# A decoder layer whose first layer norm moves from the activations into the weights

## The chip, the core and the metric

The kernel runs on one core of one Trainium2 chip. The metric is the device time of one execution in microseconds; of several runs the median counts. TensorE, VectorE, ScalarE, GpSimd (POOL in the profile; VectorE is DVE, ScalarE is ACT) and SyncE (SP) run their own instruction streams and wait for each other by semaphores. SyncE only issues DMAs here.

## The reference

A pre-norm decoder layer on x (32 batches of 128 tokens, 512 features), cut to what matters here:

```python
def _layernorm(x, axis=-1, eps=1e-05):
    m = jnp.mean(x, axis=axis, keepdims=True)
    v = jnp.var(x, axis=axis, keepdims=True)
    return (x - m) / jnp.sqrt(v + eps)
...
        q = _rope(proj(Wq, bq))
        k = _rope(proj(Wk, bk))
        v = proj(Wv, bv)
...
    x = x + _L0_attn_ref(_layernorm(x, axis=-1), L0_attn_Wq, ...)
    x = x + _L0_xattn_ref(_layernorm(x, axis=-1), ctx_2048, ...)
    x = x + _L0_ffn_ref(_layernorm(x, axis=-1), ...)
```

The first line is causal self-attention with 16 heads of 32 and rotary positions; `proj` is a product with a 512x512 matrix plus a bias. The second is cross-attention to a context, with queries and output rounded to int8 steps. The third routes each token to 8 of 64 experts. All is fp32.

## The kernel before

**Stages.** A set-up loads and splits the weights; then 32 tiles (one batch each, 128 tokens on the partitions) go through attention and routing; then 64 experts work on the rows that were scattered to them in device memory (`routed`).

**The tile steps.** The work on a tile is spread over six steps, and each engine runs `body(cur)` for cur = 1 to 37, unrolled up to 6, a loop from 7 to 32, unrolled again after that. In `body(cur)` an engine works on up to six tiles: the self-attention projections of tile cur-1, the scores and the rest of self-attention of cur-2, the first half of cross-attention of cur-3, its second half of cur-4, routing of cur-5. The order of the calls in each `body` is written by hand, one list per engine (TensorE L753, ScalarE L1103, VectorE L1513, GpSimd L1765, SyncE L403), and an engine that waits holds up all that is behind it in its list.

**The path of x before.** SyncE loads tile cur's x (`load_x`, L390, 256 KB) once the normed tile before has been made. VectorE takes mean and variance (`self_statistics`, L1461), GpSimd raises the variance to the power -0.5 (`self_power`, L1745), and in the next step VectorE refines that (`self_rsqrt`, L1353) and writes `xn = (x - mean) * factor` (`self_normed`, L1417). TensorE turns xn by four transposes (`turn_x`, L569), ScalarE copies the result as its high part, rounded to float32r (`x_hi`, L1039), VectorE subtracts that from the turned tile for the low part (`x_lo`, L1493). Weights are split in the same way, so a projection is three sets of products: high by high, high by low, low by high (`project`, L492). `queries_a` to `values_c` do these for tile cur-1 into the banks 4, 5 and 6.

**What follows the products.** VectorE's `rotate_pairs` (L1289) multiplies queries and keys in PSUM by sine and cosine in three passes, adds the rotated bias (`turned_bias`, L1305) and sums both (L1307). ScalarE copies the values out of PSUM (`copy_values`, L994). TensorE turns keys and queries (`turn_keys`, `turn_queries`) and forms the scores (`self_scores`, L589); `positions` (L555) stands between the two turns and counts the places of a routed tile for VectorE's `find_slots` (L1465). GpSimd then issues eight indirect DMAs (`scatter`, L1749), one per choice of the router. ScalarE's `copy_quantised_x` (L1048) reads bank 5, which `keys_a` (L617) overwrites, and so `keys_a` waits for it.

**GpSimd's list.** The context's high and low part (`ctx_hi`, `ctx_lo`, L1720 and L1730), two bias sums, the token numbers (`number_tokens`, L1734), three powers, the scatters.

**Set-up.** SyncE loads the matrices of 1 MB each into four staging tiles (`stage_weights`, L351); ScalarE copies each as its high part (L1170), VectorE subtracts for the low part (`weights_lo`, L1598). On SyncE the list is: x of tile 1, four matrices, constants, `body(2)` with x of tile 2, the biases, four more matrices, then the fill of `routed` in four quarters of 5 MB, two of them in `body(3)` and one in `body(4)`. On VectorE: `body(1)`, four low parts, `body(2)`, the biases, two low parts, two quantised matrices. The scatters start at cur = 6.

Of the kernel before, what the change touches and what calls it, by code (L numbers as in the profile page):

```python
# [38 lines left out]
B = 32  # L39
# [63 lines left out]
def layer(nc, x, ctxT_in, qT_w, kT_w, vT_w, oT_w, xkT_w, xvT_w, xq_w, xp_w, biases, vb, xkb, xvb, ob, xbq, xbp, routerT,  # L103
# [10 lines left out]
    with st:  # L114
# [129 lines left out]
        s_x_in, s_x_res, s_ctx = sem("x_in_loaded"), sem("x_res_loaded"), sem("ctx_loaded")  # L244
        s_x2_stored, s_scatter, s_filled = sem("x2_stored"), sem("rows_scattered"), sem("routed_filled")
# [7 lines left out]
        p_xT, p_qT, p_kT, p_xkT = sem("pe_xT"), sem("pe_qT"), sem("pe_kT"), sem("pe_xkT")  # L253
# [9 lines left out]
        a_xT, a_aT = sem("act_xT"), sem("act_attT")  # L263
# [9 lines left out]
        d_xT, d_rope = sem("dve_xT"), sem("dve_rope")  # L273
# [7 lines left out]
        g_cT = sem("pool_ctxT")  # L281
# [65 lines left out]
        def _(sp):  # L347
# [55 lines left out]
            def body(cur, quarters=()):  # L403
                if has(cur - 5):
                    store_x2(cur - 5)
                if has(cur):
                    load_x(cur)
                if has(cur - 2):
# [71 lines left out]
        def _(pe):  # L480
# [88 lines left out]
            def turn_x(m):  # L569
                if isinstance(m, int):  # L570
                    reached(pe, d_ln["self"], m, 7, 7)
                turn(1, xn, p_xT)

# [87 lines left out]
            def queries_c(m):  # L661
                if isinstance(m, int):
                    reached(pe, d_xT, m, 1, 1)
                project(4, xT_hi, xT_lo, "q", 2, False, True).then_inc(p_q, 1)
# [88 lines left out]
            def body(cur):  # L753
# [6 lines left out]
                if has(cur - 1):  # L760
                    turn_x(cur - 1)
# [115 lines left out]

            pe.wait_ge(s_ident, 16)
            body(1)
            pe.wait_ge(s_lo_dve, 3)  # L880
            pe.wait_ge(s_init, N_INIT)
            body(2)
# [75 lines left out]
        def _(act):  # L958
# [79 lines left out]

            def x_hi(m):  # L1039
                if isinstance(m, int):  # L1040
                    reached(act, p_xT, m, 1, 1)
                copy(flat(xT_hi), bank[:, 1, :], a_xT)
# [60 lines left out]
            def body(cur):  # L1103
# [32 lines left out]
                if has(cur - 1):  # L1136
                    x_hi(cur - 1)
# [30 lines left out]
            for n, (name, _) in enumerate(weights_in):  # L1168
                act.wait_ge(s_wload[n % 4], 16 * (n // 4 + 1))
# [62 lines left out]
        def _(dve):  # L1232
            def norm_start(kind, src, m):
# [3 lines left out]
                until(dve, s, nth(m, 7, 1))  # L1237
                apart(dve)
                dve.bn_aggr(c["mv"], c["stats"]).then_inc(s, 1)
                until(dve, s, nth(m, 7, 2))  # L1240
                dve.tensor_scalar(c["v"], c["mv"][:, 1:2], LN_EPS, None, ALU.add).then_inc(s, 1)  # L1241

            def norm_scale(kind, m):
# [3 lines left out]
                until(dve, s, nth(m, 7, 4))  # L1247
                dve.tensor_scalar(c["u"], c["t"], -0.5, 1.5, ALU.mult, ALU.add).then_inc(s, 1)
                until(dve, s, nth(m, 7, 5))
# [39 lines left out]
            def rotate_pairs(b, m):  # L1289
# [127 lines left out]
            def self_normed(m):  # L1417
                if isinstance(m, int):
                    reached(dve, d_ln["self"], m, 7, 6)
                norm_apply("self", x_in[:, :], xn[:, :])  # L1420

# [4 lines left out]
            def rotate(m):  # L1426
                if isinstance(m, int):
                    reached(dve, p_k, m, 3, 3)
                rotate_pairs(4, m)
# [63 lines left out]
            def x_lo(m):  # L1493
                reached(dve, a_xT, m, 1, 1)
                low_part(xT_lo, 1, xT_hi, d_xT)

# [16 lines left out]
            def body(cur):  # L1513
                if has(cur - 1):
                    self_rsqrt(cur - 1)
# [28 lines left out]
                if has(cur - 1):  # L1544
                    self_normed(cur - 1)
# [16 lines left out]
                if has(cur):  # L1562
                    self_statistics(cur)
# [14 lines left out]
                if has(cur - 1):  # L1578
                    x_lo(cur - 1)
# [23 lines left out]

            body(1)
            weights_lo(0)
            weights_lo(1)
# [108 lines left out]
        def _(pool):  # L1715
# [24 lines left out]

            def cross_power(m):
# [3 lines left out]
            def self_power(m):  # L1745
                reached(pool, d_ln["self"], m, 7, 3)
# [18 lines left out]
            def body(cur):  # L1765
# [6 lines left out]
                if has(cur - 5):  # L1772
                    number_tokens(cur - 5)
                if has(cur - 3):
                    cross_power(cur - 3)
                if has(cur):
                    self_power(cur)
# [7 lines left out]
            pool.memset(half[:, :], -0.5).then_inc(s_init, 1)  # L1785
            pool.memset(empty_row[:, :], 0.0).then_inc(s_init2, 1)
# [4 lines left out]
            pool.memset(ones_f[:, :], 1.0).then_inc(s_init, 1)  # L1791
            pool.memset(chosen_before[:, :], 0.0).then_inc(s_init, 1)

            body(1)
            pool.wait_ge(s_ident, 16)
# [4 lines left out]
            body(2)  # L1800
# [79 lines left out]
```

## Time and profile before

| | us |
|---|---|
| median of 3 runs | 1781.96 (1777.73 to 1785.57) |
| profiled execution | 1785.05 |
| its span, from the first to the last instruction | 1783.2 |
| mean granted TensorE clock | 0.90 of full speed |
| busy in the span: TensorE, VectorE, ScalarE, GpSimd | 1491, 1165, 968, 673 |

The profile is that of one execution. The set-up takes the first 55 us, the tile steps go to about 1380 us, the experts take the rest. Busy time is given by engine; PE is TensorE's products, PEld its weight loads. A wait is shown with the time that the engine was idle and with what released it: "[3.50 <-ACT xq8T L960]" means idle for 3.50 us until the instruction of line 960 that writes xq8T on ScalarE. "remote" stands where the profile found no instruction that fits.

### The profile page before, as it was taken

The page shows a single profiled execution, that of the slowest core. Times are in us where ns is not written, and L with a number is a line of the kernel's source. Part 1 is how long each engine was busy: PE and PEld are TensorE (multiplying, and loading weights), DVE is VectorE, ACT ScalarE, POOL GpSimd, SP SyncE. Part 2 cuts the span into 40 slices and gives each one's busy share as a digit, 9 for nine tenths or more (in the row PEclk, how much of TensorE's full clock was granted, in tenths as well). Part 3 has the DMA queues.
Part 4 walks back from the last instruction along what each step waited for, and adds up shares of the span by engine and source line. Part 5 has one row for each costly group of instructions (what it writes and reads, how often), then busy time and mean ns, then how long its engine had stood idle before and what let it go on. Part 6 is the DMA issues. An engine that isn't in the chain of part 4 may idle for free.

```text
span 1783.2 us, 35603 instructions
## 1 busy us (share of the span) xinstructions
PE 1491.1 (84%) x10963; PEld 1114.3 (62%) x10996; DVE 1164.9 (65%) x3111; ACT 968.1 (54%) x3345; POOL 673.3 (38%) x654
## 2 busy tenths in 40 slices
PE   3799888888888888998888888888973888888895
PEld 2577666666666666766666666666652555655563
DVE  5678777767776777876777677777772444444453
ACT  2477666665666666765666666666662333333342
POOL 0014333333333343333333334333353254445465
PEclk9799999999888899988888888898895899999998
DMA  8832222222110001000000010100039799999964
GB/s 297 331 143 90 95 89 82 92 101 77 44 34 28 30 24 35 30 24 24 24 24 24 24 28 25 31 28 24 19 91 352 204 286 269 276 251 291 277 127 50
DMA packets 159738, 195.81 MB, mean 110 GB/s; under 512 B 39541, under 2 KB 121845, under 8 KB 159680
## 3 DMA queue, kind: packets, MB, share of 16 engines
q1 hardware_dynamic: 120768, 157.27, 26.9%
q0 software_dynamic: 38912, 37.87, 10.5%
q8 instruction: 24, 0.39, 0.1%
q14 instruction: 34, 0.28, 0.0%
HBM read 127.60 MB, written 130.29 MB: 145 GB/s over the span
## 4 chain that ended last, share of the span: by engine, by line
DVE 25%; PE 22%; DMA 20%; issue 14%; another core or an unknown queue 12%; ACT 5%; DVEq 1%; POOL 0%; SPq 0%; POOLq 0%
DMA out<-x,slots 18%; PE bank L502 11%; PE bank L508 4%; ACT probs L966 3%; DVE small L1236 3%; PE bank L527 2%; DVE xn L1255 2%; DVE small L1269 2%; DVE wide_a L1305 2%; PE bank L484 2%; DVE small L1259 1%; DVE x L1311 1%; DVE wide_b L1479 1%; DVE x L1436 1%
## 5 line engine op out<-in xcount | busy, mean ns | idle before, releaser
L966 ACT ACTIVATE probs<-bank,small 128x128 f32<-128x128 f32 x1024 | 365.0, 385 | 124.2 <-DVE small L1269 123.4
L1718 POOL TENSOR_TENSOR small<-small,half 128x1 f32<-128x1 f32 x96 | 54.4, 567 | 736.2 <-DVE small L1241 734.7
L1753 POOL DMA_INDIRECT routed<-row,slots x248 | 253.1, 1021 | 133.3 <-issue 73.6
L1822 POOL DMA_INDIRECT out<-x,slots x128 | 199.1, 1555 | 201.5 <-DMA out<-x,slots 149.6
L1269 DVE TENSOR_REDUCE small<-bank 128x4 f32<-128x512 f32 x256 | 166.7, 682 | 101.3 <-remote 88.6
L966 ACT ACTIVATION_READ_ACCUMULATOR probs<-bank,small 128x1 f32 x1024 | 230.4, 225 | 0.0
L960 ACT ACTIVATE probsT<-bank 128x512 f32<-128x512 f32 x256 | 144.3, 612 | 84.0 <-PE bank L527 82.7
L527 PE MATMUL bank<-idf,probs 128*128 128x128 f32 x1024 | 160.5, 294 | 3.7 <-ACT probs L966 3.7
L527 PEld LDWEIGHTS bank<-idf,probs 128*128 128x128 f32 x1024 | 130.6, 152 | 34.7 <-issue 5.7
L502 PE MATMUL bank<-w_q_hi,xT_hi 128*128 128x512 f32 x128 | 82.6, 645 | 65.5 <-DVE xatt L1285 49.7
L1673 DVE TENSOR_SCALAR slots<-pairs 128x1 uint32<-128x1 f32 x128 | 13.7, 148 | 183.2 <-DMA out<-x,slots 170.7
L502 PE MATMUL bank<-w_k_hi,xT_hi 128*128 128x512 f32 x128 | 70.0, 547 | 60.6 <-ACT xq8T L960 60.0
L1311 DVE SCALAR_TENSOR_TENSOR x<-bank,small,xp_row 128x512 f32<-128x512 f32 x32 | 24.0, 751 | 129.2 <-PE bank L508 122.6
L1199 ACT ACTIVATE xn<-bank 128x192 f32<-128x192 f32 x64 | 21.3, 333 | 150.5 <-PE bank L906 135.9
L906 PE MATMUL bank<-w_gate_up,x_res 128*128 128x384 f32 x256 | 96.6, 524 | 0.0
L906 PE MATMUL bank<-w_gate_up,x_in 128*128 128x384 f32 x256 | 93.2, 509 | 0.5 <-issue 0.5
L1278 DVE TENSOR_TENSOR probs<-probs,small 128x512 f32<-128x512 f32 x128 | 89.8, 702 | 4.4
L502 PEld LDWEIGHTS bank<-w_q_hi,xT_hi 128*128 128x128 f32 x128 | 35.5, 277 | 90.5 <-DVE xatt L1285 55.0
L502 PEld LDWEIGHTS bank<-w_k_hi,xT_hi 128*128 128x128 f32 x128 | 30.7, 240 | 81.0 <-ACT xq8T L960 75.3
L960 ACT ACTIVATE xq8T<-bank 128x512 bf16<-128x512 bf16 x32 | 19.2, 599 | 114.4 <-remote 112.8
L906 PEld LDWEIGHTS bank<-w_gate_up,x_res 128*128 128x128 f32 x256 | 50.0, 206 | 29.2 <-issue 6.7
L906 PEld LDWEIGHTS bank<-w_gate_up,x_in 128*128 128x128 f32 x256 | 48.5, 200 | 29.5 <-issue 6.0
(242 smaller groups left out, 4023.0 us busy)
## 6 DMA issues: line engine op xcount, KB each, us to landing
w_gate_up<-in_w_gate SPq DMA_DIRECT2D x128, 192.0 KB
w_gate_up<-in_w_up SPq DMA_DIRECT2D x128, 192.0 KB
w_down<-in_w_down SPq DMA_DIRECT2D x128, 192.0 KB
routed<-empty_row SPq DMA_DIRECT2D x4, 5120.0 KB, 22.0
x_in<-in_x SPq DMA_DIRECT2D x32, 256.0 KB, 2.6
ctx_sb<-in_ctxT_in SPq DMA_DIRECT2D x32, 256.0 KB, 3.0
x_res<-in_x SPq DMA_DIRECT2D x32, 256.0 KB, 2.6
out<-x SPq DMA_DIRECT2D x32, 256.0 KB
```

The lines of the kernel that those rows point to most:

```text
L502: done = pe.matmul(bank[:, b, :], lhsT, rhs, start=first and k == 0, stop=last and k == len(steps) - 1)
L508: last = pe.matmul(bank[:, b, :], src[:, t, :], w[:, t, :], start=(t == 0), stop=(t == KT - 1))
L527: last = pe.transpose(bank[:, b, j * P:(j + 1) * P], probs[:, g, j * P:(j + 1) * P], idf[:, :])
L906: last = pe.matmul(bank[:, 2 + k % 2, 0:2 * F], rowsT[k % 2][:, t * P:(t + 1) * P], w_gu[k][:, :, t, :], start=(t == 0), stop=(t == KT - 1))
L960: act.activation(dst, src, ACT.Copy).then_inc(done, 1)
L966: last = act.activation(probs[:, g, j * P:(j + 1) * P], bank[:, b, j * P:(j + 1) * P], ACT.Exp, bias=negated[:, h:h + 1], **({"accum_out": ...
L1236: dve.bn_stats(c["stats"], src).then_inc(s, 1)
L1269: dve.tensor_reduce(negated[:, g * GH:(g + 1) * GH], bank[:, b, :].rearrange("p (j k) -> p j k", j=GH), AX_X, ALU.max, negate=True).then_i ...
L1278: dve.tensor_tensor(heads, heads, own.unsqueeze(2).to_broadcast([P, GH, P]), ALU.mult).then_inc(d_norm, 1)
L1718: pool.tensor_tensor(c["r0"], c["v"], half[:, :], ALU.pow).then_inc(g_pow[kind], 1)
L1753: pool.indirect_dma_start(routed, bass.IndirectOffsetOnAxis(ap=slots_of(m)[:, k:k + 1], axis=0), row_of(m)[:, :], None, bounds_check=SLOTS ...
L1822: pool.indirect_dma_start(out.rearrange("b p (h c) -> (b p h) c", h=2), bass.IndirectOffsetOnAxis(ap=place_of[k % 2][:, half_:half_ + 1], ...
```

## The change

x is loaded twice, once as it is, once turned (features on the partitions, `xT_in`, laid out by the host). GpSimd takes high and low part of the raw turned tile. In the set-up TensorE sums the columns of the query, key and value weights by a product with ones, and VectorE takes a 512th of that from them, in place, before they are split: a product of x with such a weight is one of x minus its mean. The row's factor is applied behind the products: in the last pass of the rope, and in the copy of the values. Gone are `self_normed`, `turn_x`, `x_hi` and `x_lo`. Statistics and factor move by one step: `self_statistics` and `self_power` now work on tile cur-1 in `body(cur)`, `self_rsqrt` on cur-2; the layer norm of the first kind counts 6 steps instead of 7.

```diff
             def load_x(m):
-                reached(sp, d_ln["self"], m - 1, 7, 7)
+                reached(sp, d_ln["self"], m - 1, 6, 1)
                 sp.dma_start(x_in[:, :], x[tile(m)]).then_inc(s_x_in, 16)
+            def load_turned_x(m):
+                reached(sp, g_xT, m - 1, 2, 2)
+                sp.dma_start(xn[:, :], xT_in[tile(m)]).then_inc(s_xT, 16)
...
             def queries_a(m):
-                reached(pe, a_xT, m, 1, 1)
+                reached(pe, g_xT, m, 2, 1)
...
+            pe.wait_ge(s_init, 2)
+            for n, b in enumerate((2, 3, 6)):
+                pe.wait_ge(s_wload[n], 16)
+                for t in range(KT):
+                    last = pe.matmul(bank[:, b, :], ones_f[:, :], STAGE[n][:, t, :], start=(t == 0), stop=(t == KT - 1))
+                last.then_inc(p_mean, 1)
...
             def copy_values(m):
...
-                copy(v_sb[:, :], bank[:, 6, :], e_v)
+                reached(act, d_ln["self"], m, 6, 6)
+                act.activation(v_sb[:, :], bank[:, 6, :], ACT.Copy, scale=ln["self"]["r"]).then_inc(e_v, 1)
...
-                act.wait_ge(s_wload[n % 4], 16 * (n // 4 + 1))
+                if n < 3:
+                    act.wait_ge(d_centred, n + 1)
...
-                until(dve, d_rope, nth(m, 5, 2))
-                dve.tensor_tensor(rot, rot, turned_bias[:, :], ALU.add).then_inc(d_rope, 1)
+                until(dve, d_rope, nth(m, 5, 3))
+                dve.tensor_tensor(rot, rot, roped[:, :], ALU.add).then_inc(d_rope, 1)
                 until(dve, d_rope, nth(m, 5, 4))
-                dve.tensor_tensor(roped[:, :], roped[:, :], rot, ALU.add).then_inc(d_rope, 1)
+                dve.scalar_tensor_tensor(out=roped[:, :], in0=rot, scalar=ln["self"]["r"], in1=turned_bias[:, :],
+                                         op0=ALU.mult, op1=ALU.add).then_inc(d_rope, 1)
...
             def self_rsqrt(m):
                 reached(dve, g_pow["self"], m, 1, 1)
+                reached(dve, e_v, m - 1, 1, 1)
                 norm_scale("self", m)
...
+            def centre(n, b):
+                dve.wait_ge(p_mean, n + 1)
+                dve.scalar_tensor_tensor(out=STAGE[n][:, :, :], in0=bank[:, b, :].unsqueeze(1).to_broadcast([P, KT, D]),
+                                         scalar=-1.0 / D, in1=STAGE[n][:, :, :],
+                                         op0=ALU.mult, op1=ALU.add).then_inc(d_centred, 1)
             body(1)
+            centre(0, 2)
+            centre(1, 3)
             weights_lo(0)
+            centre(2, 6)
             weights_lo(1)
...
+            def turned_x_hi(m):
+                reached(pool, s_xT, m, 16, 16)
+                reached(pool, p_v, m - 1, 3, 3)
+                apart(pool)
+                pool.tensor_copy(flat(xT_hi), xn[:, :]).then_inc(g_xT, 1)
+            def turned_x_lo(m):
+                reached(pool, g_xT, m, 2, 1)
+                pool.tensor_tensor(flat(xT_lo), xn[:, :], flat(xT_hi).bitcast(F32), ALU.subtract).then_inc(g_xT, 1)
```

On SyncE `load_turned_x(cur)` comes right behind `load_x(cur)`. On GpSimd the two new passes stand behind `number_tokens(cur - 5)` and ahead of `cross_power(cur - 3)`; those of tile 1 run in the set-up behind `body(1)`. `queries_c` waits for the second of them.

## Rows read from the trace of the kernel before

**Rows 1.** The page, busy time by engine, us and share of the span.

```profile
PE 1491.1 (84%) x10963; PEld 1114.3 (62%) x10996; DVE 1164.9 (65%) x3111; ACT 968.1 (54%) x3345; POOL 673.3 (38%) x654
```

**Rows 2.** Waits: engine, line, releaser, us in total, times, longest us.

```profile
ACT xq8T L960 <- remote: 112.8, 27, 4.4
```

**Rows 3.** Timeline of PE: start us, us, line, operation, [idle before <-releaser].

```profile
643.21 0.40 PE L489 MATMUL bank<-idb,xq 128*128 128x128 bf16 x4
```

**Rows 4.** Timeline of ACT, the same step.

```profile
651.34 0.60 ACT L960 ACTIVATE xq8T<-bank 128x512 bf16<-128x512 bf16 x1 [4.28 <-remote]
```

**Rows 5.** Timeline of POOL, the same step: first and last of eight scatters.

```profile
639.71 1.10 POOL L1753 DMA_INDIRECT routed<-row,slots  x1 [1.38 <-DVE chosen_before L1351]
...
649.03 0.97 POOL L1753 DMA_INDIRECT routed<-row,slots  x1 [0.31 <-issue]
```

**Rows 6.** Timeline of PE: the first key product of seven steps.

```profile
202.15 0.79 PE L502 MATMUL bank<-w_k_hi,xT_hi 128*128 128x512 f32 x1 [3.50 <-ACT xq8T L960]
...
242.78 0.80 PE L502 MATMUL bank<-w_k_hi,xT_hi 128*128 128x512 f32 x1 [2.72 <-ACT xq8T L960]
...
651.99 0.79 PE L502 MATMUL bank<-w_k_hi,xT_hi 128*128 128x512 f32 x1 [2.75 <-ACT xq8T L960]
...
692.90 0.79 PE L502 MATMUL bank<-w_k_hi,xT_hi 128*128 128x512 f32 x1 [2.73 <-ACT xq8T L960]
...
728.18 0.40 PE L502 MATMUL bank<-w_k_hi,xT_hi 128*128 128x512 f32 x1
...
770.95 0.80 PE L502 MATMUL bank<-w_k_hi,xT_hi 128*128 128x512 f32 x1 [1.86 <-ACT xq8T L960]
...
812.19 0.80 PE L502 MATMUL bank<-w_k_hi,xT_hi 128*128 128x512 f32 x1 [1.90 <-ACT xq8T L960]
```

**Rows 7.** Timeline of DVE and PE, 667 to 680 us.

```profile
667.42 0.73 DVE L1255 TENSOR_SCALAR xn<-x_in,small 128x512 f32<-128x512 f32 x1
...
671.00 1.21 DVE L1305 TENSOR_TENSOR wide_a<-wide_a,turned_bias 128x1024 f32<-128x1024 f32 x1
...
678.15 0.19 PE L546 MATMUL bank<-chosen_before,ones_b 128*128 128x64 bf16 x1
...
678.58 0.21 DVE L1340 SCALAR_TENSOR_TENSOR router<-bank,router 128x64 f32<-128x64 f32 x1
```

**Rows 8.** Windows: start:end, length, busy by engine (x), granted clock, DMA share, GB/s.

```profile
202.15:209.15 7.00, 6.78 (x25) 4.87 (x27) 3.59 (x8) 5.00 (x22) 0.00 (x0) 0.65 0.00 0
...
770.95:777.95 7.00, 6.78 (x22) 4.72 (x24) 4.16 (x11) 4.45 (x19) 0.00 (x0) 0.56 0.00 0
```

**Rows 9.** Timeline of POOL, 667 to 676 us.

```profile
667.83 1.48 POOL L1732 TENSOR_TENSOR cT_lo<-ctx_sb,cT_hi 128x512 fp32r<-128x512 f32 x1
669.28 0.39 POOL L1739 TENSOR_SCALAR row<-row 128x64 f32<-128x64 f32 x1
675.36 0.57 POOL L1718 TENSOR_TENSOR small<-small,half 128x1 f32<-128x1 f32 x1 [5.69 <-DVE small L1241]
```

**Rows 10.** Timeline of DVE: one of L1278's 128, beside GpSimd's L1732.

```profile
101.19 1.56 DVE L1278 TENSOR_TENSOR probs<-probs,small 128x512 f32<-128x512 f32 x1
```

**Rows 11.** Timeline of the set-up.

```profile
8.37 1.91 ACT L1170 ACTIVATE w_q_hi<-probs 128x2048 fp32r<-128x2048 f32 x1 [6.35 <-DMA probs<-in_qT_w]
...
18.54 2.29 DVE L1601 TENSOR_TENSOR w_xk_lo<-wide_b,w_xk_hi 128x2048 fp32r<-128x2048 f32 x1 [0.53 <-ACT w_xk_hi L1170]
...
23.33 0.43 SPq L353 DMA_DIRECT2D probs<-in_xvT_w  x1
...
29.09 0.63 PE L502 MATMUL bank<-w_q_hi,xT_hi 128*128 128x512 f32 x1
...
53.40 2.02 PE L874 MATMUL bank<-xn,ones_f 128*128 128x128 f32 x8
```

**Rows 12.** Timeline of the steps 3 and 4.

```profile
63.35 1.06 PE L484 MATMUL bank<-idf,xn 128*128 128x128 f32 x4
...
90.80 0.69 DVE L1236 BATCH_NORM_STATS2 small<-x_in 128x6 f32<-128x512 f32 x1 [3.22 <-DMA x_in<-in_x]
```

More of the change, by code:

```diff
@@ L100, in apart, with layer @@
     eng.nop(nofuse=True)
-def layer(nc, x, ctxT_in, qT_w, kT_w, vT_w, oT_w, xkT_w, xvT_w, xq_w, xp_w, biases, vb, xkb, xvb, ob, xbq, xbp, routerT,
+def layer(nc, x, xT_in, ctxT_in, qT_w, kT_w, vT_w, oT_w, xkT_w, xvT_w, xq_w, xp_w, biases, vb, xkb, xvb, ob, xbq, xbp, routerT,
           w_gate, w_up, w_down, cos_t, sin_t, ident_f, causal, prior, slot0, out):
@@ L272, in layer @@
         d_ln = {k: sem(f"dve_ln_{k}") for k in ln}
-        d_xT, d_rope = sem("dve_xT"), sem("dve_rope")
+        LN_STEPS = {"self": 6, "cross": 7, "ffn": 7}
+        d_rope = sem("dve_rope")
+        d_centred = sem("weights_centred")
         d_max, d_norm, d_xmax = sem("dve_max"), sem("dve_normed_probs"), sem("dve_xmax")
@@ L407, in body @@
                     load_x(cur)
+                if has(cur):
+                    load_turned_x(cur)
                 if has(cur - 2):
@@ L876, in turn_quantised_weights @@
                 last.then_inc(s_wT, 1)
+            pe.wait_ge(s_init, 2)
[4 more added lines that the diff above has]
+                last.then_inc(p_mean, 1)
+            body(1)
             pe.wait_ge(s_ident, 16)
-            body(1)
             pe.wait_ge(s_lo_dve, 3)
+            body(2)
             pe.wait_ge(s_init, N_INIT)
-            body(2)
             turn_quantised_weights()
@@ L1037, in copy_cross_keysT @@
                 last.then_inc(e_xkT, 1)
[L1039 to L1042, printed above, removed]
             def exp_1(m):
@@ L1415, in cross_max_3 @@
                 group_max(1, 3, xnegmax, d_xmax)
[L1417 to L1420, printed above, removed]
             def att_lo(m):
@@ L1513, in body @@
             def body(cur):
-                if has(cur - 1):
-                    self_rsqrt(cur - 1)
+                if has(cur - 2):
+                    self_rsqrt(cur - 2)
                 if has(cur - 5):
@@ L1543, in body @@
                     cross_max_3(cur - 4)
-                if has(cur - 1):
-                    self_normed(cur - 1)
                 if has(cur - 3):
@@ L1561, in body @@
                     shares(cur - 5)
-                if has(cur):
-                    self_statistics(cur)
+                if has(cur - 1):
+                    self_statistics(cur - 1)
                 if has(cur - 5):
@@ L1577, in body @@
                     cross_average(cur - 4)
-                if has(cur - 1):
-                    x_lo(cur - 1)
                 if has(cur - 2):
@@ L1763, in bias_residual, with body @@
                 pool.tensor_tensor(x_res[:, :], x_res[:, :], att_bias[:, :], ALU.add).then_inc(g_res, 1)
-            def body(cur):
+            def body(cur, split=True):
                 if has(cur - 3):
@@ L1773, in body @@
                     number_tokens(cur - 5)
+                if has(cur - 1) and split:
+                    turned_x_hi(cur - 1)
+                if has(cur - 1) and split:
+                    turned_x_lo(cur - 1)
                 if has(cur - 3):
                     cross_power(cur - 3)
-                if has(cur):
-                    self_power(cur)
+                if has(cur - 1):
+                    self_power(cur - 1)
                 if has(cur - 5):
@@ L1790, in _ @@
             pool.memset(ones_b[:, :], 1.0).then_inc(s_init, 1)
-            pool.memset(ones_f[:, :], 1.0).then_inc(s_init, 1)
             pool.memset(chosen_before[:, :], 0.0).then_inc(s_init, 1)
             body(1)
+            turned_x_hi(1)
+            turned_x_lo(1)
             pool.wait_ge(s_ident, 16)
@@ L1798, in _ @@
                 pool.tensor_copy(dst, src).then_inc(s_init, 1)
-            body(2)
+            body(2, split=False)
             pool.iota(row[:, D:ROW:2], pattern=[[0, E]], base=-P, channel_multiplier=1,
@@ L1860 @@
     arrays = {
-        "x": a["x"], "ctxT_in": a["ctx_2048"].transpose(0, 2, 1),
+        "x": a["x"],
+        "xT_in": a["x"].transpose(0, 2, 1).reshape(B, KT, P, P).transpose(0, 2, 1, 3).reshape(B, P, D),
+        "ctxT_in": a["ctx_2048"].transpose(0, 2, 1),
         "qT_w": a["L0_attn_Wq"].T, "kT_w": a["L0_attn_Wk"].T, "vT_w": a["L0_attn_Wv"].T, "oT_w": a["L0_attn_Wo"].T[by_place],
```

36 lines of the change are left out of this document (15 added, 21 removed).

## The prediction

> **What bounds the kernel now.** I read the page first: TensorE has 84% of the span, no other engine over 65% [rows 1], so TensorE looks like the bound. The waits speak against that: 27 times, 112.8 us together, ScalarE sits idle before it copies the quantised query tile, and the releaser is one that the profile can't name ("remote") [rows 2]. One step's timeline shows what happens. TensorE turns that tile at 643.21 [rows 3]; ScalarE gets to read it at 651.34 [rows 4], 8 us later. Between them, from 639.71 to 650.0, GpSimd issues the eight scatters of a routed tile [rows 5]. TensorE's events reach the other engines late while these are issued; that is what the rows show, the cause they don't. The copy frees the bank of the key projection, which starts at 651.99. Once, at 728.18, the keys started without a wait, 35.28 us after those before [rows 6]: in that step GpSimd had paused after its first scatter.
>
> So the path of a step is: keys up to the cross output (TensorE), second sum to slots (VectorE), scatters (GpSimd), copy (ScalarE), keys. On TensorE the work from the keys to the token positions has no gap either; its last product for the positions ends at 678.34, and VectorE takes them up at 678.58 [rows 7]. That is 0.24 us of slack: VectorE and TensorE both set the time of the slots.
>
> Then the clock. TensorE idles ahead of the keys (2.75 us in the row of 651.99), and the keys start at the lower level, 1.2 GHz. Over the 7 us from their start the mean granted clock is 0.65 in one step and 0.56 in another [rows 8], that is 4.9 and 6.2 us at 1.2 GHz. These two steps last 40.63 and 41.24 us; one in the regular run of them (651.99 to 692.90) lasts 40.91 [rows 6]. The other 1.3 us at half speed cost 0.65 us, and the two steps differ by 0.61. I read this as a lock: a step that begins early spends more of its keys at 1.2 GHz and is longer, one that begins late is shorter, and both go back to the same 40.9. So **what a step saves, the half-clock stretch takes back**, as long as that can grow, and what a step loses it gives, up to half of its 4.9 to 6.2 us.
>
> **The change in the loop, part by part.** *Four transposes of x gone (TensorE).* About 0.44 us at full clock, behind the positions and ahead of the scores, whose events the scatters hold anyway: nothing. Without that cover it would be 0.44 x 32 = 14 us. *The copy of the high part (ScalarE) and x_lo (VectorE) gone, 0.6 us each.* Both lie where these engines wait for the held events: nothing; late next is still the quantised copy. *self_normed gone (VectorE).* 0.73 us [rows 7], of which 0.08 overlap with the next instruction, on the path: -0.65. *The rope.* Its sum waits for the third product instead of the second: +0.1, the overlap that it loses. The last pass gets a second operation and a factor: +0.1 at most, +0.07 taken, as no row shows this form at this size. *Two passes new on GpSimd.* By the context's rows 1.48 us for the subtraction, and less for the copy [rows 9]. They wait for the value products of the tile before, which end as GpSimd comes free at 669.67; its next task starts at 675.36, so some 2.1 us go into a gap of 5.7. But they run beside the rope's sum (1.21 us from 671.00), which reads two SBUF tiles. Where such an instruction of 0.69 us ran beside a GpSimd subtraction it took 1.56 [rows 10], +0.87. The lower end is nothing, if the sum gets ahead of the subtraction. I take +0.5, between them.
> Sum on the path: -0.65 + 0.17 + 0.5 = 0.0 us a step; bounds -0.24 (more the positions don't let through) and +0.4. Both are within what the lock was seen to take: **0 in the 27 steps with held events**.
> The Trainium skill (SBUF — State Buffer, "Who interferes with whom") is harder here: a VectorE instruction with two SBUF inputs and a GpSimd instruction that reads SBUF shut each other out for the whole instruction. By that rule the row's 1.56 is a wait and not a slower pass, and a rope that comes second would make this sum about +1.0 a step instead of 0.0.
>
> *Waits and queues.* On SP the x load now goes behind this step's x statistics, ten microseconds later than behind self_normed, and the turned tile behind GpSimd's subtraction; context and residual queue behind both. Four loads of 256 KB thus start close together just ahead of the scatters. They are read 25 to 40 us later: covered; if they weren't, GpSimd's context copy would be late first. The factor's chain on VectorE waits for the value copy of the tile before, half a step old; the scaled value copy and the rope wait for a factor made at the start of the body: nothing. The other load's bytes (8 MB in all) meet idle DMA engines in the loop.
>
> **Set-up.** This lies outside the lock, and work is added to it. *Column sums (TensorE).* 12 fp32 products of 512 columns. Four of 128 columns took 2.02 us, with the last one's end, at 1.2 GHz [rows 11], some 1.7 us from start to start; a matrix is four times as wide: 6.8 us at 1.2 GHz, 3.4 at 2.4. The query weights land at 8.3, with the turned tile loaded ahead of them at about 9.0. The first projections of the kernel before, TensorE's first work, are still slow at 29.09 (0.63 us a matmul, where 0.40 is the full clock) [rows 11], 6 us after its start; so I take the first sums at 1.2 GHz and the others at 2.4: ready at 15.9, 19.3 and 22.7.
> *Centring (VectorE).* A pass over 2048 elements is 2.29 us [rows 11]; three of about 2.35. Before, VectorE had its fourth low part done at 20.83. After, from the second sums (19.3, less 0.4 as the clock may rise earlier), two centrings and four low parts stand in a row: 2 x 2.35 + 4 x 2.29 = 13.9, done at 32.8: +12.0. Tile 2's x load and behind it on SP the biases and the next weights (issued at 23.33 before) now wait for tile 1's statistics, which VectorE makes only then, so all that follows is later by the same, and 0.5 us more for the extra tile's bytes: **+12.5 us**; bounds +8.5 (all sums at 2.4 GHz) and +18 (all at 1.2 GHz).
>
> **First steps, before the lock.** Step 3: the turn of x stands straight ahead of the scores, 0.9 us without its overlap, at 1.2 GHz [rows 12], self_normed ahead of the rope: -1.1. Step 4: VectorE waits 3.22 us for an x that is loaded behind the fill of the routed table [rows 12], and TensorE behind VectorE; that statistics now read an x loaded ahead of the fill: -3.2. Steps 5 and 6: -0.5 together. Sum -4.8.
>
> **Sum:** +12.5 - 4.8 + 0 = +7.7 us. The profiled execution took 1785.05 us (span 1783.2), so 1792.8 for one like it; the median of the runs, 1781.96, is 3.1 lower, and against it I forecast **1790**.
>
> **Rivals.**
> *The sums stay at half clock (slower).* If TensorE's clock rises late, or it pauses between matrices, the third sums come near 29.6, the fourth low part near 38.8, and set-up is +18, the whole +13: 1795. It decides where the second sums come later than 21 us. For it: the 0.63 at 29.09. Against: the sums are one unbroken stretch. 0.13.
> *The rope waits out the subtraction, and no lock takes it (slower).* -0.65 + 0.17 + 1.48 = +1.0 in 32 steps: +32 more, 1822. It decides if GpSimd starts its subtraction before the rope's sum and 40.9 is no fixed length. Against it are the lengths that go back to 40.9. 0.06. The rule of the Trainium skill named above (SBUF — State Buffer) would give this wait.
> *The saving carries through (faster).* No lock, or it slips: -0.24 to -0.48 in 27 steps, -6 to -13: 1777 to 1784. For it: a half-clock stretch longer than 6.2 us isn't in the rows. 0.12.
> *The scores escape the scatters (faster).* TensorE comes to them 0.44 us earlier. If their events then get through, steps are like that at 728.18: the three steps from 692.90 to 812.19 took 119.3 us against 122.7 for three regular ones, 3.4 less; 27 times is 92: 1698, or part of it. Against: in the regular step the tile is released 1.3 us after the last scatter, so it goes by the scatters, not by the scores. 0.11.
> That the change doesn't do what it says I see no room for: fewer engines touch x, and both SBUF tiles are filled as before.
>
> **Numbers.** The forecast has 0.58, the rivals the chances above. The range, 1766 to 1800, takes in the bounds of the set-up and leaves out the second rival and escaped scores, 0.17. A measurement here can tell 0.5%, 8.9 us, from no change. Slower by more: both slower rivals and a third of the forecast's own spread, 0.38. Faster by more: escaped scores and over half of the carried saving, 0.18. Same: 0.44.
>
> **What would show it.** Right: keys 40.9 us apart in the loop and "remote" waits as before; the fourth low part near 33 and the first keys of step 3 some 11 us later; no wait of VectorE for x in step 4; the rope's sum longer than 1.21 us. Wrong: steps that hold another length; the quantised copy less than 10 us behind the first scatter; GpSimd's rsqrt later than VectorE asks for it; a low part in the set-up before 28 or after 38.

## The result and the profile after

The changed kernel takes **1789.29 us** (median of 13 runs, 1782.86 to 1795.21) against 1780.63 us (13 runs, 1772.30 to 1788.62) for the kernel before on the same chip: ratio **1.0048, 95% interval 1.0030 to 1.0066**. That is 8.7 us: small, but the interval does not reach 1. Medians here take in all runs of a kernel; ratios leave out single runs more than 1.5% above its fastest. The profiled execution took 1788.26 us, its span 1786.3.

The page, busy time by engine, which answers to [rows 1]. TensorE lost 104 instructions and 33 us, ScalarE and VectorE lost work too, VectorE's busy time grew all the same, and GpSimd took over 64 instructions and 81 us:

```profile
PE 1458.0 (82%) x10859; PEld 1084.6 (61%) x10892; DVE 1171.5 (66%) x3050; ACT 951.4 (53%) x3313; POOL 754.8 (42%) x718
```

Waits (us in total, times, longest). The first answers to [rows 2] and has not moved:

```profile
ACT xq8T L968 <- remote: 112.9, 27, 5.0
```

The set-up, to lay beside [rows 11]: timelines of TensorE (the column sums), VectorE (the first centring, the fourth low part, the bias rows) and SP (tile 2's load, the next weight).

```profile
9.31 5.24 PE L884 MATMUL bank<-probs,ones_f 128*128 128x512 f32 x8 [9.31 <-DMA probs<-in_qT_w]
14.39 3.60 PE L884 MATMUL bank<-probsT,ones_f 128*128 128x512 f32 x8
17.83 3.60 PE L884 MATMUL bank<-wide_a,ones_f 128*128 128x512 f32 x8
...
14.59 2.29 DVE L1601 SCALAR_TENSOR_TENSOR probs<-bank,probs 128x2048 f32<-128x2048 f32 x1 [14.59 <-PE bank L884]
...
29.04 2.28 DVE L1596 TENSOR_TENSOR w_xk_lo<-wide_b,w_xk_hi 128x2048 fp32r<-128x2048 f32 x1
...
40.11 0.69 DVE L1621 TENSOR_TENSOR turned_bias<-x,cos_sb 128x512 f32<-128x512 f32 x1 [7.71 <-DMA x<-in_biases]
...
31.95 0.33 SPq L396 DMA_DIRECT2D x_in<-in_x  x1
...
33.74 0.43 SPq L357 DMA_DIRECT2D probs<-in_xvT_w  x1
```

The sums are ready at 14.6, 18.0 and 21.4 us. The fourth low part ends at 31.3 (20.8 before) and the next weight is issued at 33.74 (23.33 before), 10.5 and 10.4 us later. VectorE idles 7.71 us (3.51 before) for bias rows that stand on SP behind tile 2's load.

The regular steps, the rows that answer to [rows 6]: first key products of six steps.

```profile
251.91 0.80 PE L512 MATMUL bank<-w_k_hi,xT_hi 128*128 128x512 f32 x1 [4.23 <-ACT xq8T L968]
...
292.15 0.79 PE L512 MATMUL bank<-w_k_hi,xT_hi 128*128 128x512 f32 x1 [2.63 <-ACT xq8T L968]
...
332.79 0.80 PE L512 MATMUL bank<-w_k_hi,xT_hi 128*128 128x512 f32 x1 [2.80 <-ACT xq8T L968]
...
455.35 0.80 PE L512 MATMUL bank<-w_k_hi,xT_hi 128*128 128x512 f32 x1 [3.50 <-ACT xq8T L968]
...
660.16 0.79 PE L512 MATMUL bank<-w_k_hi,xT_hi 128*128 128x512 f32 x1 [2.78 <-ACT xq8T L968]
...
701.11 0.76 PE L512 MATMUL bank<-w_k_hi,xT_hi 128*128 128x512 f32 x1
```

Steps of 40.24 and 40.64 us grow to 40.95 (660.16 to 701.11). Against the kernel before the keys are 9.1 us late at 251.91 and 8.2 late at 660.16 and 701.11: through the regular steps the loop adds nothing. Only the step before the last tile's keys differs for good, 37.93 us against 40.61, so these (1268.06 against 1262.62) are 5.4 us late. Yet the work in a step did grow. Three timelines: VectorE from the second sum to the slots in the kernel before, the same in the changed one, and GpSimd's subtraction beside that:

```profile
660.75 0.75 DVE L1311 SCALAR_TENSOR_TENSOR x<-bank,small,xp_row 128x512 f32<-128x512 f32 x1 [4.44 <-PE bank L508]
...
679.62 0.18 DVE L1351 TENSOR_TENSOR chosen_before<-chosen_before,chosen 128x64 bf16<-128x64 bf16 x1
```

```profile
668.30 0.75 DVE L1317 SCALAR_TENSOR_TENSOR x<-bank,small,xp_row 128x512 f32<-128x512 f32 x1 [4.37 <-PE bank L518]
...
677.99 1.37 DVE L1310 TENSOR_TENSOR wide_a<-wide_a,roped 128x1024 f32<-128x1024 f32 x1
679.40 2.18 DVE L1312 SCALAR_TENSOR_TENSOR roped<-wide_a,small,turned_bias 128x1024 f32<-128x1024 f32 x1
...
687.74 0.18 DVE L1357 TENSOR_TENSOR chosen_before<-chosen_before,chosen 128x64 bf16<-128x64 bf16 x1
```

```profile
678.37 2.13 POOL L1753 TENSOR_TENSOR xT_lo<-xn,xT_hi 128x512 fp32r<-128x512 f32 x1
```

From the second sum to the end of the slots it was 19.05 us and is 19.62, **+0.57 a step**, although a pass of 0.65 us is gone. The collision that the prediction priced at 0.5 us on the rope's sum is 0.16 there, but 0.9 on the rope's last pass, which takes 2.18 us; an undisturbed one takes 1.28 (below). The order of the ends tells how: the sum ends at 679.36, GpSimd's pass at 680.50, the last pass at 681.58. GpSimd's pass, 1.28 us long where the rope is not beside it (five passes, below), ends 1.14 behind the sum; VectorE's last pass, 1.28 alone, ends 1.08 behind GpSimd's. So within some 0.2 us they take turns.

What gave the 0.57 back lies ahead of the second sum: from the keys' start to it (651.99 to 660.75, and 660.16 to 668.30) it was 8.76 us and is 8.14. That is the clock. Windows over the 7 us from the keys' start (length, busy by engine, granted clock, DMA share, GB/s), first the kernel before, then the changed one, the same step:

```profile
651.99:658.99 7.00, 6.78 (x23) 4.90 (x25) 4.15 (x11) 4.68 (x20) 0.00 (x0) 0.60 0.00 0
```

```profile
660.16:667.16 7.00, 6.78 (x28) 4.98 (x30) 3.67 (x9) 5.30 (x24) 0.00 (x0) 0.70 0.00 0
```

A mean of 0.60 is 5.6 us at 1.2 GHz, 0.70 is 4.2: 1.4 us less at half speed, worth 0.7 us beside the 0.62 that were saved.

### The profile page after: what moved, and what is told of

Read it like the earlier page. It is cut to its first block, busy times and chain, and to the rows that moved or that the text cites. A ratio compares the mean times of both kernels' runs of the same rounds, so it can differ in the third digit from the quotient of the medians.

```text
span 1786.3 us, 35602 instructions
## 1 busy us (share of the span) xinstructions
PE 1458.0 (82%) x10859; PEld 1084.6 (61%) x10892; DVE 1171.5 (66%) x3050; ACT 951.4 (53%) x3313; POOL 754.8 (42%) x718
## 3 DMA queue, kind: packets, MB, share of 16 engines
q0 software_dynamic: 38912, 37.87, 10.4%
## 4 chain that ended last, share of the span: by engine, by line
DVE 26%; PE 19%; DMA 18%; issue 15%; another core or an unknown queue 11%; ACT 5%; DVEq 1%; POOL 0%; SPq 0%; POOLq 0%
DMA out<-x,slots 18%; PE bank L512 9%; PE bank L518 4%; ACT probs L974 3%; DVE small L1241 3%; DVE small L1274 3%; PE bank L537 2%; DVE wide_a L1310 2%; DVE roped L1307 2%; PE bank L494 1%; DVE x L1317 1%; DVE attT_lo L1271 1%; DVE wide_a L1301 1%; DVE wide_a L1304 1%
## 5 line engine op out<-in xcount | busy, mean ns | idle before, releaser
L512 PE MATMUL bank<-w_q_hi,xT_hi 128*128 128x512 f32 x128 | 63.7, 498 | 69.1 <-DVE xatt L1290 31.7
L512 PEld LDWEIGHTS bank<-w_q_hi,xT_hi 128*128 128x128 f32 x128 | 28.0, 219 | 91.7 <-DVE xatt L1290 35.7
L968 ACT ACTIVATE xq8T<-bank 128x512 bf16<-128x512 bf16 x32 | 19.2, 599 | 114.5 <-remote 112.9
L1753 POOL TENSOR_TENSOR xT_lo<-xn,xT_hi 128x512 fp32r<-128x512 f32 x32 | 66.5, 2080 | 2.7
```

What stands on the lines that cost most here:

```text
L512: done = pe.matmul(bank[:, b, :], lhsT, rhs, start=first and k == 0, stop=last and k == len(steps) - 1)
L968: act.activation(dst, src, ACT.Copy).then_inc(done, 1)
L1753: pool.tensor_tensor(flat(xT_lo), xn[:, :], flat(xT_hi).bitcast(F32), ALU.subtract).then_inc(g_xT, 1)
```

## The experiments

Ratios are to the kernel before on the same chip. That matters here: the kernel before itself took 1781 to 1785 us in three sets of runs, and 1687 and 1692 us in two sets on another chip. The first four kernels ran on a chip of the first kind, the next seven on the other, the last on the first kind again.

**1. The means left in the weights.** Edit: no column sums, no centring, ScalarE waits for the loads alone. It leaves out the subtraction of the mean.

```
-            centre(0, 2)
-            centre(1, 3)
             weights_lo(0)
-            centre(2, 6)
...
-                if n < 3:
-                    act.wait_ge(d_centred, n + 1)
```

> Left out: the mean is not taken out of the query, key and value weights (12 column-sum products and three centring passes gone), so queries, keys and values lack the subtraction of the mean. The set-up theory (all of the change's loss is set-up, outside the lock): VectorE's fourth low part is done near 20.8 us again instead of 31.3, the loop holds 40.9 us a step, and the time falls by 10 us against the changed kernel, to 1779 us. Rival, the loop's first steps take the start back: the fourth low part moves by the same 10.5 us, but the first key products of the loop's regular steps move by less than 4 us, and the time falls by 3 us, to 1786.

1782.09 us against 1785.02, ratio 0.9981 (0.9966 to 0.9997); that is 0.0067 under the changed kernel's 1.0048, **-12.0 us** with some 4 either way. The fourth low part ended at 22.1 us, and the keys stay 7 to 8 us earlier through the loop (243.69 and 653.02 where the changed kernel has 251.91 and 660.16). The set-up theory holds; the rival's 3 us do not.

**2. Bias rows and last weights first on SP.**

```
             load_constants()
-            body(2)
             load_biases()
             for n in range(len(STAGE), len(matrices_in)):
                 stage_weights(n)
+            body(2)
```

> SP issues the bias rows and the last four weights before tile 2's loads, which wait for tile 1's statistics. The set-up theory: part of the loss is only the place on SP's queue. VectorE's wait of 7.71 us for the biases goes, the high part of the last cross-value weight moves from 42.7 to about 35 us, and the time falls by 7 us, to 1782. Rival, the last weights are paced by the staging buffers, which VectorE frees late anyway (low parts end at 22.5 to 31.3 us): 0 to -3 us, 1786 to 1789.

1786.70 us, ratio 1.0003 (0.9981 to 1.0025): **-8 us** to the changed kernel, some 5 either way. VectorE's wait for the biases is gone and the cross-value weight's high part starts at 32.28 instead of 42.70. The keys come 6.9 us earlier at the step of 251.91 and 5.8 at that of 660.16 (245.00 and 654.35). So some 6 to 8 of the set-up's 10.5 us can be had back by the queue's order alone, with the centring where it is.

**3 and 4. Two and five passes more on VectorE's path.**

```
+            def extra_passes(m):
+                for one in unread:
+                    dve.tensor_reduce(one, x2[:, :], AX_X, ALU.max)
...
+                if has(cur - 5):
+                    extra_passes(cur - 5)
                 if has(cur - 3):
                     att_lo(cur - 3)
```

> Two VectorE reductions of 512 columns (0.69 us each by the rows of the same form) stand where the normalising pass stood, between the FFN statistics and the low part of the attention; nothing reads them. The lock theory: VectorE reaches the slots 1.4 us later by itself, the half-clock stretch over the keys shrinks from 4.3 to about 1.5 us past the keys' start, and the steps stay at 40.9 to 41.0 us; time 1789, within 4 us of the changed kernel. Rival, every step carries it: 42.3 us a step, +1.4 x 32 = +44, 1833. Rival, VectorE is not on the path: no change and no shorter half-clock stretch either.

> Five such reductions, 3.4 us. The lock theory with its bound: the half-clock stretch over the keys lasts 4.3 us past their start and can give half of that, 2.1 us; it vanishes, and the other 1.3 us stay in each step: 42.2 us, +1.3 x 30 = +40, 1829. Rival, every step carries all of it: +3.4 x 32 = +110, 1898. Rival, no bound and the lock gives all: 1789.

Two passes: 1796.11 us, ratio 1.0064 (1.0039 to 1.0089), +3 us to the changed kernel, some 5 either way; steps of 40.88 to 41.05 us from 252.78 to 703.59. The lock held, but the dose was smaller than meant: with the rope 1.3 us later, GpSimd's pass stood in front of the rope's sum (1.57 us) and no longer of its last pass (1.28), so 0.5 us were left (20.10 from the second sum to the slots), and the clock of the keys' 7 us rose to 0.76, which gives 0.4. The rope's last pass in VectorE's timeline, and the window of the keys:

```profile
682.75 1.28 DVE L1313 SCALAR_TENSOR_TENSOR roped<-wide_a,small,turned_bias 128x1024 f32<-128x1024 f32 x1
```

```profile
662.56:669.56 7.00, 6.78 (x30) 5.00 (x32) 3.71 (x9) 5.73 (x26) 0.00 (x0) 0.76 0.00 0
```

Five passes: 1888.10 us, ratio **1.0573** (1.0540 to 1.0607). Both lock expectations missed, and the rival that carries all came (1898 us expected). The clock gave nothing (0.69 over the keys), and the steps grew by the whole +3.4. The first keys of two steps and VectorE's look at the positions, in the timeline, and the window of the keys:

```profile
615.48 0.80 PE L513 MATMUL bank<-w_k_hi,xT_hi 128*128 128x512 f32 x1 [2.83 <-ACT xq8T L969]
...
659.87 0.80 PE L513 MATMUL bank<-w_k_hi,xT_hi 128*128 128x512 f32 x1 [3.58 <-ACT xq8T L969]
...
689.79 0.22 DVE L1347 SCALAR_TENSOR_TENSOR router<-bank,router 128x64 f32<-128x64 f32 x1 [1.34 <-PE bank L557]
```

```profile
659.87:666.87 7.00, 6.78 (x27) 4.97 (x29) 3.10 (x7) 5.24 (x24) 0.00 (x0) 0.69 0.00 0
```

The passes took 3.05 us, the collision's 1.0 went, and 1.34 came new: TensorE waits for the rope before it counts the token positions, so VectorE now waits for TensorE. The steps start at 43.9 and come to rest at 44.35 to 44.40 us: a second length, 3.4 us above the first. So the lock was seen to take some tenths of a microsecond, and not 3.4; doses between two and five passes were not tried on these chips.

**5. GpSimd's passes moved out of the rope's way.**

```
+                if has(cur - 3):
+                    cross_power(cur - 3)
                 if has(cur - 1) and split:
                     turned_x_hi(cur - 1)
                 if has(cur - 1) and split:
                     turned_x_lo(cur - 1)
-                if has(cur - 3):
-                    cross_power(cur - 3)
```

> GpSimd makes the two parts of the turned x after the cross rsqrt instead of ahead of it, out of the rope's way. The collision theory: the rope's last pass falls from 2.18 to about 1.3 us and its sum from 1.37 to 1.2, so VectorE reaches the slots 1.0 us earlier by itself. The lock theory: the half-clock stretch over the keys grows by twice that, from 4.3 to about 6 us past the keys' start, the steps stay at 40.9 us, and the time stays within 4 us of the changed kernel (ratio 1.005 to the kernel before). Rival, every step keeps it: -1.0 x 27 = -27, 1762 us (0.990).

**6. Three passes.** The edit of 3 and 4 with three.

> Three reductions of x2 ahead of the attention's low part. Two of them moved the rope out of GpSimd's way and left +0.5 us a step, five left +3.4 and steps of 44.4 us. Three should leave about +1.1 us by the work alone (0.6 for the third). The lock theory: steps stay at 40.9 us and the half-clock stretch past the keys' start shrinks from 3.4 to about 2.2 us; time near 1797, ratio 1.007. Rival, every step carries what is left: 42.0 us a step, +1.1 x 30 = +33, 1822 (1.023). Rival, the step goes to the next length it holds, 44.4: near 1888 (1.057).

**7. One scatter of eight.** `for k in range(TOPK)` becomes `range(1)`, and the counts that wait for scatters go with it.

> Left out: seven of a tile's eight scatters to the routed table, so most routed rows stay empty; the experts' work is as before. The theory that GpSimd's issuing of the scatters holds TensorE's events: ScalarE's wait for the quantised tile (112.9 us over 27 steps) falls below 30 us, the keys start some 4 us sooner, and a step takes the next shorter length that it can hold, 3.4 us less: 37.5 us; -3.4 x 27 = -92, near 1697 us (0.953). Rival, the lock holds 40.9 whatever the work: 1789. Rival, the events are late for another reason: waits and time as in the changed kernel.

**8. Keys first, in a bank of their own.** The bank that the change freed takes the turned quantised tile.

```
-                turn_bf16(5, xq8, p_q8T)
+                turn_bf16(1, xq8, p_q8T)
...
-                reached(pe, a_q8T, m - 2, 1, 1)
+                reached(pe, g_xT, m, 2, 1)
```

and `keys_a`, `keys_b`, `keys_c` stand ahead of `queries_a` on TensorE.

> The quantised tile is turned in bank 1, which the change has freed, so the keys need not wait for its copy; all twelve key products stand ahead of the queries and fill TensorE's wait of 5 us behind the cross values. Theory: the keys leave the path, and behind the held events TensorE has some 4 us less to do, at most 0.4 us of which the half-clock stretch could ask back again as there are fewer products in it; the step goes to the next shorter length, 37.5 us, and the time to 1789 - 3.4 x 27 = 1697 us (0.953). Rival, the lock holds 40.9: 1789 (1.005). Rival, TensorE's key work was not on the path, as VectorE sets the slots: steps shorter by less than 1 us, 1765 to 1789.

These four ran where the kernel before takes 1686.78 us. There no length holds: with the passes moved the steps went from 33.5 to 41.1 us, with half-clock stretches in some and none in others. Medians and ratios: passes moved 1700.51, 1.0083 (1.0052 to 1.0115); three passes 1752.36, 1.0383 (1.0322 to 1.0444); one scatter 1563.43, **0.9261** (0.9215 to 0.9306); keys first 1728.19, 1.0238 (1.0191 to 1.0286). What they say stands beside the changed kernel's own time on this chip, which came next.

One scatter goes further than expected: the wait for the quantised tile is no longer among the rows, the clock is full in the loop's regular steps, and such a step is 32.65 us. Keys first won nothing (1.0238 against 1.019 below): in a good step TensorE worked 32.67 us of 35.88, and ScalarE's wait for the quantised tile is still there, 69.5 us in all. The keys were the first to be seen waiting for the held events, not the only ones.

**9 to 11. The changed kernel on that chip, the passes moved, and pauses between the scatters.**

> The changed kernel itself, unchanged, on the chip of the two kernels that follow. The chip of x_split_late ran the kernel before 98 us faster than the others (1687 against 1785 us), with steps of 35.2 to 41.1 us in place of one length. Theory: how soon the held events get through differs from chip to chip; if this chip is of the slower kind, 1.0048 to the kernel before and steps of 40.9 us; if it is of the faster kind, no lock protects the loop, so the collision (+0.6 a step) shows beside the set-up: +8 + 0.6 x 27 = +24 (1.014). Rival, the loop's difference is nothing on any chip: +8 there too (1.005).

> The kernel of x_split_late beside the changed kernel on one chip. The lock theory, on a chip with steps of 40.9 us: within 4 us of the changed kernel, the half-clock stretch past the keys' start longer than 4.3 us. Rival there: -1.0 x 27 = -27 us. On a chip of the faster kind, without one length: 10 to 27 us less than the changed kernel.

> GpSimd does a one-column power (0.57 us by the rows of its kind) after each of the first seven scatters of a tile. Theory: TensorE's events are held only while GpSimd goes from one scatter to the next without a longer gap than 0.3 us, as the step in which it paused 2.9 us had its events on time; with gaps of some 0.9 us they get through after the first scatter. The scatters end 4 us later, the waits for the quantised tile fall from 112.9 to below 40 us, and steps fall to about 35.3 us, as after that pause: -5.5 x 27 = -150, near 1640 us (0.92) where the changed kernel takes 1789, and -50 us or more where it takes 1690 to 1710. Rival, the events wait for the last scatter whatever the gaps: the scatters end 4 us later and so do the steps, 44 to 45 us: +100, 1890 (1.06).

The edit of the third:

```
                     pool.indirect_dma_start(...)
+                    if k < TOPK - 1:
+                        pool.tensor_tensor(pauses[k], ones_f[:, 0:1], half[:, :], ALU.pow)
```

The kernel before took 1691.73 us here. The changed kernel: 1724.70, ratio **1.0190** (1.0141 to 1.0239), 33 us slower. Passes moved: 1701.98, ratio 1.0010 (0.9964 to 1.0057). By the medians that is 23 us under the changed kernel, by the ratios 30, with some 13 either way, and by the ratio of the first set, 1.0083, 18. That is 0.7 to 1.1 us for each of 27 steps, as expected, but the reason expected is not in the trace. VectorE from the second sum to the slots with the passes moved, GpSimd's subtraction beside it, and the same rows of VectorE in the changed kernel, both on this chip:

```profile
630.83 0.75 DVE L1317 SCALAR_TENSOR_TENSOR x<-bank,small,xp_row 128x512 f32<-128x512 f32 x1 [4.02 <-PE bank L518]
...
641.79 1.28 DVE L1312 SCALAR_TENSOR_TENSOR roped<-wide_a,small,turned_bias 128x1024 f32<-128x1024 f32 x1
...
646.36 1.25 DVE L1338 CAST chosen<-router 128x64 bf16<-128x64 f32 x1
...
650.65 0.18 DVE L1357 TENSOR_TENSOR chosen_before<-chosen_before,chosen 128x64 bf16<-128x64 bf16 x1
```

```profile
646.28 1.29 POOL L1753 TENSOR_TENSOR xT_lo<-xn,xT_hi 128x512 fp32r<-128x512 f32 x1
```

```profile
638.72 0.75 DVE L1317 SCALAR_TENSOR_TENSOR x<-bank,small,xp_row 128x512 f32<-128x512 f32 x1 [2.43 <-PE bank L518]
...
654.97 0.17 DVE L1338 CAST chosen<-router 128x64 bf16<-128x64 f32 x1
...
658.17 0.18 DVE L1357 TENSOR_TENSOR chosen_before<-chosen_before,chosen 128x64 bf16<-128x64 bf16 x1
```

The rope is free (1.28), but the cast ahead of the slots now waits out GpSimd's pass, and the path is 20.00 us where it was 19.63: 0.37 longer, not 1.0 shorter. Most of the gain lies behind it: from the slots to the next keys the regular steps take 9.5 and 10.2 us on average in the two profiles with the passes moved, and 11.3 in the changed kernel. The held events get through sooner there; why, no row shows. Three passes against the changed kernel: 1.0383 - 1.0190, +33 us by the ratios, some 13 either way, as the rival that carries all had it. In the profiles VectorE's path is 0.72 us longer (20.36) and the mean regular step 0.75 (39.51 against 38.76): there the loop keeps what VectorE's path loses.

The wait for the quantised tile in the changed kernel there, and in the timeline the first keys of three steps, 41.03 and 38.13 us apart, the last near full clock:

```profile
ACT xq8T L968 <- remote: 64.0, 26, 4.9
```

```profile
441.92 0.79 PE L512 MATMUL bank<-w_k_hi,xT_hi 128*128 128x512 f32 x1 [2.72 <-issue]
...
482.95 0.80 PE L512 MATMUL bank<-w_k_hi,xT_hi 128*128 128x512 f32 x1 [4.09 <-ACT xq8T L968]
...
521.08 0.50 PE L512 MATMUL bank<-w_k_hi,xT_hi 128*128 128x512 f32 x1 [1.26 <-issue]
```

The pauses: 1582.69 us, ratio **0.9384** (0.9345 to 0.9422), 142 us under the changed kernel. All eight scatters are issued, and a step is 32.65 us, as with one. GpSimd's timeline and the window of a step:

```profile
555.41 1.09 POOL L1768 DMA_INDIRECT routed<-row,slots  x1 [1.38 <-DVE chosen_before L1358]
556.53 0.69 POOL L1772 TENSOR_TENSOR small<-ones_f,half 128x1 f32<-128x1 f32 x1
557.35 1.05 POOL L1768 DMA_INDIRECT routed<-row,slots  x1
...
569.04 1.04 POOL L1768 DMA_INDIRECT routed<-row,slots  x1 [0.18 <-issue]
```

```profile
500.00:532.65 32.65, 32.12 (x288) 25.25 (x287) 29.66 (x77) 24.86 (x94) 22.52 (x26) 1.00 0.14 41
```

TensorE is busy for 32.12 us of 32.65 at full clock. The last scatter starts 13.6 us behind the first, against 9.3 in [rows 5], and no wait for the quantised tile is left in the loop. So the events wait not for the last scatter but for a gap between two that is long enough. That it is the gap and not the instruction in it fits the step before 728.18 in the kernel before, where GpSimd did nothing for 2.92 us behind its first scatter:

```profile
721.60 1.10 POOL L1753 DMA_INDIRECT routed<-row,slots  x1 [1.38 <-DVE chosen_before L1351]
725.62 0.99 POOL L1753 DMA_INDIRECT routed<-row,slots  x1 [2.92 <-issue]
```

Some 0.8 us, pause included, always did here. 0.3 us did now and then on this chip, where in the regular steps the changed kernel's keys start 9.4 to 13.0 us behind the end of the slots, and not in the regular steps of the others, where that is 13.1 to 13.3.

**12. Pauses, passes moved, biases first: all three.**

> The pauses between the scatters, the turned x made after the cross rsqrt, and the bias rows and last weights ahead of tile 2's loads on SP, all three in the changed kernel. With the pauses alone a step of 32.65 us has TensorE busy for 32.12, and its one wait is 0.53 us for the rope. Theory: the rope comes 0.9 us earlier, the wait goes and steps take 32.1 to 32.2 us, -0.5 x 28 = -14; set-up -7; so 1583 - 21 = 1562 us, 0.926 of the kernel before where that takes 1690, 0.876 where it takes 1783. Rival, GpSimd, busier by the pauses, makes the turned x too late for the queries and keys or the factor too late for the scatters: steps above 32.65 us and 1576 or more.

1589.87 us against 1780.66, ratio **0.8927** (0.8902 to 0.8953). The set-up's 8.4 us came (keys at 193.98 where the pauses alone had 202.42), but most steps are 33.12 us, not 32.1: the rival's time, though not by its mechanism. GpSimd's pass no longer meets the rope; it meets the cast of 64 columns ahead of the slots, as it did without the pauses (1.25 above). With the pauses alone that cast takes 0.17 us. VectorE's and GpSimd's timelines, and TensorE's wait between 200 and 900 us:

```profile
579.86 1.26 DVE L1339 CAST chosen<-router 128x64 bf16<-128x64 f32 x1
```

```profile
579.78 1.29 POOL L1754 TENSOR_TENSOR xT_lo<-xn,xT_hi 128x512 fp32r<-128x512 f32 x1
```

```profile
PE bank L526 <- DVE chosen_before L1358: 14.1, 21, 0.7
```

The cast ends 0.05 us behind GpSimd's pass: it waited it out. The slots come later, and TensorE waits up to 0.7 us for them before the scores. Pauses with the biases first and the passes left where the change put them was not tried.

## Why the prediction was right, and where it was not

The forecast of 1790 us and the lengths it hung on came out, on a chip of the kind that the profile of before is from. In part that is luck: set-up and first steps were each some 2 us off, one way and the other. Step by step:

*Set-up, +12.5 us.* 10.5 measured (fourth low part 31.3, forecast 32.8). The first matrix's sums took 5.2 us and not 6.8, as the clock rose within them, and the row of two centrings and four low parts 13.3 and not 13.9; the other two sums, 3.6 each, were as taken. That it goes straight through is shown: without the centring the keys are 7 to 8 us earlier through the loop, and the time falls by 12 us with some 4 either way. That SP's order alone can give most of it back is shown too, by 6 to 7 us at the keys and 8 in the time.

*First steps, -4.8.* -2.6 measured. Behind a set-up of +10.5 the keys of step 3 are 12.3 us late (11.4 forecast), so this step gave back nothing of its 1.1. Those of step 4 are only 7.2 late, and VectorE's wait for x is gone, as forecast; those of step 5 are 7.3 and of step 6 7.9 late, so the 0.5 did not come either. The sum at step 6, +7.9, is the forecast's +7.7 by two errors that cancel. The 2.7 us that the last step gives back in the profile were not in the forecast.

*The loop, 0.* Right in its result, on these chips, though a term of its sum was mis-sized, because the clock took the difference. The sentence that failed is "I take +0.5, between them": the collision is 1.06 us, and most of it sits on the rope's last pass, which the prediction priced only for its form (+0.07; it is 1.28 against 1.22 undisturbed). The sum on the path is +0.57, outside the bounds of -0.24 to +0.4. The Trainium skill (SBUF — State Buffer, "Who interferes with whom") has VectorE and GpSimd shut each other out when VectorE reads two SBUF tiles and GpSimd reads SBUF too. The trace agrees within some 0.2 us, in both orders: GpSimd's pass of 1.28 us took 2.13 beside the sum, and the last pass of 1.28 took 2.18 beside GpSimd. The prediction's sum by that rule, about +1.0 a step, is nearly as far from +0.57 on the other side as its own 0.0.

*The lock.* Shown for tenths of a microsecond: +0.57 by the change and +0.5 by two passes left the steps at 40.9 to 41.0 us, with the lost half-clock time to match. "Up to half of its 4.9 to 6.2 us" is refuted as a rule for any dose: +3.36 by five passes was carried in full. Why a step comes to rest at 40.95 or at 44.4 us is not settled.

*Where the prediction stops.* The lock was seen only where the events wait for the last scatter in every regular step. On the other chip it doesn't hold, and there the second rival's two conditions are met (rope beside subtraction, no lock), at +0.57 a step and not +1.0: 1.019, +33 us with some 8 either way. The set-up's 8 and 27 times 0.57 make 23 of it; for the rest no row speaks, as the kernel before was not profiled there. The 18 to 30 us that went when GpSimd's passes were moved do not prove the collision's price, as VectorE's path did not get shorter. The forecast spoke of one comparison; the change is worse than that comparison shows.

*Scores escaping the scatters.* Rightly left at a small chance for this change (the wait is 112.9 us as before), but its price was too low: with events on time steps are 32.65 us, 8.3 less, not 3.4.

## What to carry to other kernels

A step whose length doesn't answer to small edits isn't at its bound: find what holds it (here GpSimd's row of scatters with 0.3 us between them), open that, and then price edits. Work moved to GpSimd "into a gap" has to be laid beside VectorE's instructions one by one, also the short ones: a cast of 0.17 us paid 1.1 us. When an edit saves the time that was expected, look whether the path it was to shorten is shorter: with GpSimd's passes moved it was longer. And in a set-up look at what stands on the loading queue behind the wait that an edit delays.

## What the runs showed of the hardware that was not expected

- TensorE's events reached the other engines some 8 us late while GpSimd issued eight indirect DMAs 0.3 us apart; an instruction of 0.6 us between them ended that, -142 us of 1725. What holds the events no row shows.
- The same kernel took 1785 us on one chip and 1687 on another; with the pauses 1583 on the second, and 1590, with two more edits, on a third whose kernel before took 1781.
- On chips of the first kind steps came to rest at 40.95 us and, with 3.4 us more work, at 44.4.
- A VectorE cast of 64 columns from fp32 to bf16 waited out a GpSimd subtraction of 1.29 us: 1.26 us beside it, 0.17 alone.
